# Rests of the feed-forward weights no longer stored, and one If/Else a pass in place of an If a product

**Profiler page.** The page is one execution under the profiler, slowest core; times in us unless marked ns, Lnnn a source line. Parts: engine busy times, 40 slices in busy tenths (PEclk is TensorE's granted clock), DMA queues, the critical chain, the costliest instruction groups (busy, mean ns, idle before and its releaser), DMA issues. The chain is left out here.

```text
span 4228.1 us, 51797 instructions
## 1 busy us (share of the span) xinstructions
PE 3622.5 (86%) x17261; PEld 2184.3 (52%) x17261; DVE 3335.4 (79%) x3710; ACT 2513.7 (59%) x3575; POOL 2750.5 (65%) x2024
## 2 busy tenths in 40 slices
PE   5788898989999898989998898999999898998513
PEld 3364555646464555646464554647464554646201
DVE  4514788979898887979897897979888898979694
ACT  2335566657667566657666675656656666756432
POOL 0131666768686776768586676869587676868563
PEclk8698999999999999999999999999999999999756
DMA  4630211203030211203030110203020110203000
GB/s 164 238 115 16 75 41 41 80 6 115 1 105 16 75 46 41 81 10 111 1 105 17 60 61 24 97 6 115 1 95 26 61 61 26 95 6 101 0 5 5
DMA packets 69442, 247.83 MB, mean 59 GB/s; under 512 B 9601, under 2 KB 10113, under 8 KB 68737
## 3 DMA queue, kind: packets, MB, share of 16 engines
q1 hardware_dynamic: 66816, 235.28, 16.8%
q10 hardware_dynamic: 2304, 8.39, 0.5%
HBM read 212.19 MB, written 31.46 MB: 58 GB/s over the span
## 5 line engine op out<-in xcount | busy, mean ns | idle before, releaser
L680 POOL TENSOR_TENSOR kept<-kept,hb 128x512 f32<-128x512 f32 x640 | 809.7, 1295 | 64.8 <-DVE hb L1940 64.6
L1931 DVE TENSOR_TENSOR_SCAN hb<-ps,hb 128x512 f32<-128x512 f32 x640 | 745.4, 1206 | 17.3 <-ACT ps L1388 13.0
L942 PE MATMUL ps<-hid_bhi,wring 128*128 128x512 f32 x1536 | 627.8, 409 | 71.5 <-issue 54.8
L942 PE MATMUL ps<-hid_blo,wring 128*128 128x512 f32 x1536 | 619.1, 403 | 0.0
L1388 ACT ACTIVATE ps<-kept,a_neg 128x512 f32<-128x512 f32 x640 | 423.0, 691 | 174.4 <-DVE hb L1931 174.4
L942 PE MATMUL ps<-hid_ahi,wring 128*128 128x512 f32 x1280 | 516.6, 404 | 8.1 <-POOL hid_alo L695 8.1
L648 POOL TENSOR_TENSOR kept<-kept,hb 128x1024 f32<-128x1024 f32 x128 | 300.5, 2363 | 333.2 <-DVE hb L1875 309.7
L942 PE MATMUL ps<-hid_alo,wring 128*128 128x512 f32 x1280 | 504.9, 394 | 0.0
L2003 DVE TENSOR_REDUCE room<-ps 128x4 f32<-128x2048 f32 (+3 forms) x256 | 375.9, 1489 | 154.8 <-PE ps L1118 137.3
L633 POOL TENSOR_SCALAR_AFFINE_SELECT room<-room 128x512 f32<-128x512 f32 x256 | 215.4, 854 | 369.5 <-ACT room L1595 369.4
L1940 DVE TENSOR_TENSOR hb<-hb,ps 128x512 f32<-128x512 f32 x640 | 404.5, 675 | 0.1
(11 more groups left out here) (200 smaller groups left out, 7624.8 us busy)
## 6 DMA issues: line engine op xcount, KB each, us to landing
wring<-w_hi SPq DMA_DIRECT2D x352, 512.0 KB, 3.4
kept<-in_wffn SPq DMA_DIRECT2D x22, 512.0 KB, 6.1
w_hi<-wring SPq DMA_DIRECT2D x22, 512.0 KB, 7.0
w_lo<-wrest SPq DMA_DIRECT2D x22, 512.0 KB, 5.0
xn<-in_x_fm SPq DMA_DIRECT2D x17, 512.0 KB, 3.5
out_fm<-xc ACTq DMA_DIRECT2D x16, 512.0 KB, 5.4
room<-in_wmod SPq DMA_DIRECT2D x2, 1536.0 KB, 8.2
win<-in_win SPq DMA_DIRECT2D x1, 1024.0 KB, 8.5
```

Of the source, the lines that this page charges most:

```text
L680: pool.tensor_tensor(acc[:, m, :], acc[:, m, :], hb[:, s % 8, :], ALU.add).then_inc(acc_done, 1)
L942: mm = pe.matmul(bank(bk), wring[:, r % 3, at + k * P:at + (k + 1) * P], src[i][:, k, :], start=(k == 0 and i == 0), stop=(k == K - 1 and ...
L1931: dve.tensor_tensor_scan(hb[:, s % 8, :], bank(2 + m % 2), hb[:, s % 8, :], 0.0, ALU.mult, ALU.add).then_inc(scanned, 1)
```

**Timings so far.**

- median of 3 runs: 4227.83 us (4219.31 to 4231.45)
- span of the profiled execution: 4228.1 us
- PE busy: 3622.5 us (86%)
- DVE busy: 3335.4 us (79%)
- POOL busy: 2750.5 us (65%)
- ACT busy: 2513.7 us (59%)
- DMA: 247.83 MB, mean 59 GB/s

**Reference program.**

```python
x = L0_attn_x                                  # 16 x 512 x 256, fp32
mod = (_silu(L0_c) @ L0_wmod).reshape(16, 6, 1, -1)
sa, ca, ga, sb, cb, gb = (mod[:, i] for i in range(6))      # ga, gb kept away from zero
h = _layernorm(x) * (1 + ca) + sa
x = x + ga * attention(h, Wk, Wq, Wv, Wu, ...)  # 16 heads of 16, causal, normalised q and k
h = _layernorm(x) * (1 + cb) + sb
x = x + gb * ffn(h)
# second layer: the same frame (L1_c, L1_wmod) around a selective scan and a quantised linear layer
x = x + ga * scan_block(h, ...)                # 512 channels, 16 states
x = x + gb * (dequant(x) @ dequant(w).T + bias)

def ffn(x):                                    # _tlin(x, w, s) = einsum('bsi,oi->bso', x, w) * s
    h = silu(_tlin(x, w1_w, w1_s)) * _tlin(x, w2_w, w2_s)    # 256 -> 1024
    h = gelu(_tlin(h, h1_w, h1_s))                           # 1024 -> 1024
    h = gelu(_tlin(h, h2_w, h2_s))                           # 1024 -> 1024
    return _tlin(h, w3_w, w3_s)                              # 1024 -> 256
# every ffn weight w*_w, h*_w: jax.random.randint(key, shape, -1, 2).astype(float32)
```

**Patch.** The rests are no longer stored: VectorE subtracts in place, in the stage tile, and only measures. The store of a rounded tile is issued one step sooner, the next load of the stage waits for the measurement. TensorE's pass has one If/Else around its whole feed-forward stretch (with the spreads and sums that lie in it), once with fp32 matmuls on raw tiles, once with fp32r matmuls on the stored ones. SyncE has one If/Else a pass too. The first three tiles are loaded at the end of pass 0's block. ScalarE's, VectorE's and GpSimd's orders are as they were.

```diff
-        wrest = sb("wrest", [P, 2, HM * P], F32R)
+        wraw = sb("wraw", [P, 2, HM * P])
         w_hi = nc.dram_tensor("w_hi", (FT, P, HM * P), F32).ap()
-        w_lo = nc.dram_tensor("w_lo", (FT, P, HM * P), F32).ap()
...
         def split_sync(sp):
-            for t in range(FT + 2):
+            for t in range(FT + 1):
                 if t < FT:
                     if t >= 3:
-                        sp.wait_ge(w_split, t - 2)
+                        sp.wait_ge(w_measured, t - 2)
                     sp.dma_start(stage[:, t % 3, :], a["wffn"][t]).then_inc(stage_loaded[t % 3], 16)
-                if t >= 2:
-                    r = t - 2
+                if t >= 1:
+                    r = t - 1
                     sp.wait_ge(w_rounded, r + 1)
                     sp.dma_start(w_hi[r], wring[:, r % 3, :].bitcast(F32)).then_inc(hi_stored[r % 3], 16)
-                    sp.wait_ge(w_split, r + 1)
-                    sp.dma_start(w_lo[r], wrest[:, r % 2, :].bitcast(F32)).then_inc(lo_stored[r % 2], 16)
...
         def split_act(act, t):
...
                 if t >= 3:
                     act.wait_ge(hi_stored[t % 3], 16 * (t // 3))
+                    act.wait_ge(w_split, t - 2)
                 act.activation(wring[:, t % 3, :], stage[:, t % 3, :], ACT.Copy).then_inc(w_rounded, 1)
 
         def split_dve(dve, t):
             if t < FT:
                 dve.wait_ge(w_rounded, t + 1)
-                if t >= 2:
-                    dve.wait_ge(lo_stored[t % 2], 16 * (t // 2))
-                dve.tensor_tensor(wrest[:, t % 2, :], stage[:, t % 3, :], wring[:, t % 3, :].bitcast(F32), ALU.subtract).then_inc(w_split, 1)
+                dve.tensor_tensor(stage[:, t % 3, :], stage[:, t % 3, :], wring[:, t % 3, :].bitcast(F32), ALU.subtract).then_inc(w_split, 1)
                 dve.wait_ge(w_split, t + 1)
-                dve.tensor_reduce(rest_max[:, t:t + 1], wrest[:, t % 2, :].bitcast(F32), AX.X, ALU.max,
+                dve.tensor_reduce(rest_max[:, t:t + 1], stage[:, t % 3, :], AX.X, ALU.max,
                                   apply_absolute_value=True).then_inc(w_measured, 1)
...
             with nc.Block() as block:
-                @block.sync
-                def _(sp):
-                    first_tiles(sp)
-
                 @block.vector
                 def _(dve):
+                    dve.wait_ge(w_measured, FT)
...
             if first:
                 split_sync(sp)
+                sp.wait_ge(w_split, FT)
+                first_tiles(sp)
...
-                if pre:
-                    sp.wait_ge(acc_init, since(acc_init, IM))
-                    sp.wait_ge(u_ready, since(u_ready, 2))
                 with sp.If(has_rest > 0):
-                    for r in range(2):
-                        sp.dma_start(wrest[:, r, :].bitcast(F32), w_lo[r]).then_inc(rest_loaded[r], 16)
-                for r in range(3, FT):
-                    wait_tile_used(sp, since, r - 3)
-                    sp.dma_start(wring[:, r % 3, :].bitcast(F32), w_hi[r]).then_inc(w_loaded[r % 3], 16)
-                    with sp.If(has_rest > 0):
-                        if r == 3:
-                            wait_tile_used(sp, since, 0)
-                            sp.dma_start(wrest[:, 0, :].bitcast(F32), w_lo[2]).then_inc(rest_loaded[0], 16)
-                        wait_tile_used(sp, since, r - 2)
-                        sp.dma_start(wrest[:, r % 2, :].bitcast(F32), w_lo[r]).then_inc(rest_loaded[r % 2], 16)
+                    for r in range(FT):
+                        if r >= 2:
+                            wait_tile_used(sp, since, r - 2)
+                        sp.dma_start(wraw[:, r % 2, :], a["wffn"][r]).then_inc(raw_loaded[r % 2], 16)
+                with sp.Else():
+                    for r in range(3, FT):
+                        wait_tile_used(sp, since, r - 3)
+                        sp.dma_start(wring[:, r % 3, :].bitcast(F32), w_hi[r]).then_inc(w_loaded[r % 3], 16)
...
-            def product(bk, r, at, src, K, fresh=None):
+            def wait_tile(r, exact):
+                if exact:
+                    pe.wait_ge(w_loaded[r % 3], since(w_loaded[r % 3], 16 * (r // 3 + 1)))
+                else:
+                    pe.wait_ge(raw_loaded[r % 2], since(raw_loaded[r % 2], 16 * (r // 2 + 1)))
+
+            def product(bk, r, at, src, K, exact, fresh=None):
 
                 for k in range(K):
-                    if k == K - 1:
-                        with pe.If(has_rest > 0):
-                            pe.wait_ge(rest_loaded[r % 2], since(rest_loaded[r % 2], 16 * (r // 2 + 1)))
-                            for i in range(K):
-                                if fresh is not None:
-                                    pe.wait_ge(hid_split, since(hid_split, fresh + i + 1))
-                                for part_of in src:
-                                    pe.matmul(bank(bk), wrest[:, r % 2, at + i * P:at + (i + 1) * P], part_of[:, i, :],
-                                              start=False, stop=False)
                     if fresh is not None:
                         pe.wait_ge(hid_split, since(hid_split, fresh + k + 1))
                     for i in range(2):
-                        mm = pe.matmul(bank(bk), wring[:, r % 3, at + k * P:at + (k + 1) * P], src[i][:, k, :],
-                                       start=(k == 0 and i == 0), stop=(k == K - 1 and i == 1))
+                        cols, x = slice(at + k * P, at + (k + 1) * P), src[i][:, k, :]
+                        if exact:
+                            w = wring[:, r % 3, cols]
+                        else:
+                            w, x = wraw[:, r % 2, cols], x.bitcast(F32)
+                        mm = pe.matmul(bank(bk), w, x, start=(k == 0 and i == 0), stop=(k == K - 1 and i == 1))
                 return mm
...
+            def feed_forward(exact):
+                up(0, exact)
+                up(1, exact)
...
+                mid(17, exact)
+
+            if ffn:
+                with pe.If(has_rest > 0):
+                    feed_forward(False)
+                with pe.Else():
+                    feed_forward(True)
+            else:
+                feed_forward(True)
```

More of the change, by code:

```diff
@@ L185, in build @@
         w_loaded = [sem(f"w_loaded{i}") for i in range(3)]
-        rest_loaded = [sem(f"rest_loaded{i}") for i in range(2)]
+        raw_loaded = [sem(f"raw_loaded{i}") for i in range(2)]
         hi_stored = [sem(f"hi_stored{i}") for i in range(3)]
-        lo_stored = [sem(f"lo_stored{i}") for i in range(2)]
         stage_loaded = [sem(f"stage_loaded{i}") for i in range(3)]
@@ L423, in split_sync @@
         def split_sync(sp):
-            for t in range(FT + 2):
+            for t in range(FT + 1):
                 if t < FT:
                     if t >= 3:
-                        sp.wait_ge(w_split, t - 2)
+                        sp.wait_ge(w_measured, t - 2)
                     sp.dma_start(stage[:, t % 3, :], a["wffn"][t]).then_inc(stage_loaded[t % 3], 16)
-                if t >= 2:
-                    r = t - 2
+                if t >= 1:
+                    r = t - 1
                     sp.wait_ge(w_rounded, r + 1)
                     sp.dma_start(w_hi[r], wring[:, r % 3, :].bitcast(F32)).then_inc(hi_stored[r % 3], 16)
-                    sp.wait_ge(w_split, r + 1)
-                    sp.dma_start(w_lo[r], wrest[:, r % 2, :].bitcast(F32)).then_inc(lo_stored[r % 2], 16)
             for i in range(3):
                 sp.wait_ge(hi_stored[i], 16 * len(range(i, FT, 3)))
-            for i in range(2):
-                sp.wait_ge(lo_stored[i], 16 * len(range(i, FT, 2)))
         def split_act(act, t):
@@ L512, in build @@
         for i in range(2):
-            each("ffn", 16 * len(range(i, FT, 2)), rest_loaded[i])
+            each("ffn", 16 * len(range(i, FT, 2)), raw_loaded[i])
         each("pre", 1, xd_done, xd_split, dt_exp, dt_log, dt_ready)
@@ L941, in product, with up @@
                     for i in range(2):
-                        mm = pe.matmul(bank(bk), wring[:, r % 3, at + k * P:at + (k + 1) * P], src[i][:, k, :],
-                                       start=(k == 0 and i == 0), stop=(k == K - 1 and i == 1))
+                        cols, x = slice(at + k * P, at + (k + 1) * P), src[i][:, k, :]
[4 more added lines that the diff above has]
+                        mm = pe.matmul(bank(bk), w, x, start=(k == 0 and i == 0), stop=(k == K - 1 and i == 1))
                 return mm
-            def up(n):
+            def up(n, exact):
                 if ffn:
@@ L963, in up, with mid @@
                     if n % 2 == 0:
-                        pe.wait_ge(w_loaded[r % 3], since(w_loaded[r % 3], 16 * (r // 3 + 1)))
+                        wait_tile(r, exact)
                     for i in range(2):
-                        mm = product(4 + 2 * (n % 2) + i, r, ((n % 2) * 2 + i) * DC * P, h_parts, DC)
```

(56 more changed lines are left out.)

**Predicted.** The prediction looked for the gain in pass 0's weight split, with DMA engines busy 89% and VectorE's remaining work limiting it; steady passes unchanged. Sum: 4227.8 - 12 + 0 = 4216 us, range 4202 to 4238.

**Effect.** Run time stayed within half a per cent, down by 0.31%.

Over 20 executions each, before took 4229.69 us and after 4215.57 us in the median; the ratio is 0.9969, 95% interval 0.9961 to 0.9978, about 13 us. Executions of one kernel spread wider than that (4206.9 to 4228.64 us after, 4217.88 to 4241.51 before), so the profiled pair, 4228.1 and 4209.6 us, shows 18.5 us and is one draw of each.

The account below looks back on a forecast made before the run.

Parts of the forecast that it names:

- The flag stays at "no rest": All passes: weights are small whole numbers, rests are zero, so the fp32 branch never runs and its price isn't counted.
- The skipped branches were hidden already: Steady passes, TensorE: matmuls follow a quarter-microsecond apart without a gap, so removing 34 skipped branches a pass gains 0 us.
- The long jump over the unused copy vanishes in the idle stretch ahead of up(0): Steady passes, TensorE: one added jump falls where it idles 3.5 us for the layer norm's split, costing nothing.
- The case feared: 16 passes: the jump refills TensorE's instruction stream, 2 us each, 32 us against 12, about 4248 us; slower given 0.16.
- Of ScalarE's 39.1 us of waiting for stage tiles, 25 go, and half of these reach the end: Pass 0, weight split: a third of the traffic dropped cuts ScalarE's waits by perhaps 25 us, 12 reaching the end.
- VectorE's 22 us of idle time as the cap of the gain: Pass 0, split stage: VectorE keeps 53 us of subtractions and reductions, with only 22 us idle, limiting the gain.
- Nothing moves in the steady passes, 0 us: Passes after pass 0: nothing on the critical path is removed and the jump is hidden, so the term is 0 us.

**Why the prediction came out right, and where its steps did not.**

The forecast was 4216 us, 12 us under before; measured were 4215.57 us and a ratio of 0.9969 (0.9961 to 0.9978), about 13 us. The total was met by luck: two sizes missed and made up for each other, 5.1 us in pass 0 in place of 12, and about 8 us in later passes in place of nothing.

**The main cause.** The gain comes with the changed split of the weights in pass 0, not with the branches. With the split changed alone, and all 34 Ifs a pass left in, the kernel took 4216.47 us (0.9976 of before, 0.9962 to 0.9989). With the If/Else a pass alone, and the rests still stored, it took 4227.16 us (0.9995, 0.998 to 1.0009). What pass 0 shows of the gain is 5.1 of the about 13 us: the first feed-forward matmul comes at 226.30 us in place of 231.44. The runs put these 5 us down to the traffic of the rests. From its start to the flag the split stage took 127.9 us with each rest stored once, 123.4 us in the changed kernel, which stores none, and 146.3 us with each stored twice. The other parts of the changed split don't account for it: with the stores of the rounded tiles two steps behind, as before, and no store of rests the stage took 122.8 us, and a subtraction takes 1213 ns in place and 1215 ns into a tile of its own. The store alone wasn't taken out of the kernel before, and the stage also ran at a granted clock of 0.65 before and 0.67 after; how much of the 4.5 us the clock passes on isn't known. The other 8 us come in later passes, and their cause stays open.

**The flag stays at "no rest": right.** The weights are -1, 0 and 1, and the products on raw tiles don't occur in the trace after, which has the same 17,261 matmuls.

**The skipped branches were hidden already: right.** TensorE's sequencer went from 546 compare-and-branches to 18, and steps from pass to pass in which both kernels spent the same time at the low clock, to 0.3 us, differ by 0.3 us at most, but for the one behind the turn of the kernel's loop (1.0 us). With the branches changed alone the nine such steps differ from those of before by 0.13 us at most. The Trainium skill ("Advanced Engine Details and Errata", Control Flow Timing) has a compare-and-branch at about 108 ns, so 528 of them would be, as an estimate from that page, 57 us if they lay on the path. Here they don't: the kernel with the branches changed alone gained nothing that can be measured.

**The long jump over the unused copy vanishes in the idle stretch ahead of up(0): right.** The stretch was 3.47 us before and 3.46 us after in the same pass. The forecast's reason holds too: at each of the 16 passes, before, after and with no branch at all, up(0), the first product, starts 0.10 us behind the end of GpSimd's split of the layer norm. The kernel with no branch took 4222.19 us, no less than the changed one. The case feared, 2 us at each pass and 4248 us, has no trace in any run.

**Of ScalarE's 39.1 us of waiting for stage tiles, 25 go, and half of these reach the end: mis-sized.** The wait fell by 6.3 us, to 32.8, and the first feed-forward matmul came 5.1 us sooner (231.44 to 226.30 us), not 12. The DMA share of the stage did fall, 0.89 to 0.68, and where the DMA engines had been full (share 1.01 at 379 GB/s from 95 to 126 us) it fell to 0.79. But relief there was taken for time saved in proportion. The second store of the rests costs 18.4 us, the first 4.5. In five kernels without the store ScalarE waits 30 to 34 us for loads all the same. By the program's order a load isn't issued before an earlier tile has been rounded and measured, and SyncE waits 46.6 us for roundings and 36.6 us for measurements. Storing the rounded tiles two steps behind, as before the change, only moved SyncE's wait to the measurement (65.8 us) and gave 0.6 us. Which of these waits holds the stage now stays open, as they were only taken away one at a time.

**VectorE's 22 us of idle time as the cap of the gain: wrong in kind.** With 64 of 1024 columns measured, 22.0 us of its work are gone from pass 0, and the split stage didn't shorten (123.7 against 123.4 us). VectorE is busy for 79 us of 100 there in the changed kernel, and this part of its work still isn't what holds it.

**Nothing moves in the steady passes, 0 us: missed as a term of the sum.** In the profiled pair 13.4 of 18.5 us come after pass 0, and 11.4 of these in three passes that took 239.1 to 239.2 us before and 235.0 to 235.6 after, with the same instructions. In a long pass 10.2 us of the attention ran at a granted clock of 0.50 (1.2 GHz), in a short one at 1.00 (2.4 GHz). The Trainium skill ("TensorE: Matmul & The Clock Gate", Part 1: The HAM clock gate) says that the gate's activity window runs freely and doesn't reset when a kernel starts. The traces fit it: the same work gets the low stretch in one pass and not in the next. So does the spread of about 10 us to either side among executions of one kernel.

**What stays open.** The first feed-forward matmul comes 2.6, 4.6, 5.1, 6.8 and 7.0 us sooner than before in the five traces without the store, 5.2 in the mean. Two feed-forwards later it is 0.8 to 5.9 us, 3.2 in the mean, as in two of the five these steps ran 76 and 81 us at the low clock, where before ran 62; and the kernel with the branches changed alone, whose split is as before, is 3.1 us late there. The ratios of the five, 0.9969 to 0.9989, put them 5 to 13 us under before. Of ten steady steps, the loop's turn left out, 7, 5 and 8 have the long low stretch (17 us at the low clock in the step) in the three kernels that store rests, and 4, 5, 4, 4 and 4 in the five that don't. So a few microseconds may come from passes that meet the low clock less often, but one trace a kernel doesn't show that it is more than chance, and no run shows a way in which pass 0 would bring it about.

**What to carry to other kernels.**

Here 34 skipped branches a pass cost nothing, as the matmuls around them stood 0.23 us apart with and without them: look at the spacing of the instructions on both sides of a branch before counting it as a gain. Taking out the stores of the rests, a third of the stage's traffic, gave 4.5 us of 128 although the DMA engines had been busy for 89% of its main part; ask which wait lets the next load be issued, since that wait stays. Where executions differ by as much as the change is worth, match instruction by instruction in two traces and add up the gain by stages, and check the granted clock in every stage that seems to have moved.

**What had not been expected.**

- Steady passes of identical work come in two lengths, about 235.4 and 239.1 us, by one low-clock stretch of 10.2 us in the attention (clock 0.50 against 1.00). A few of 236.3 to 236.6 us, in four of the kernels, lie between.
- TensorE's jump over a whole feed-forward's unused instructions (352 matmuls) is not to be seen: 3.46 us idle with it, 3.47 before, and the next matmul 0.10 us behind the end of what it waits for.
- The 331 GB/s at a DMA share of 0.89 of before is a mean that hides 31 us at 1.01 and 379 GB/s; with the rests stored twice the stage moved 373 GB/s at 0.96. The Trainium skill ("DMA: Bandwidth & Descriptors", Measured (HBM→SBUF, ...)) has 341 GB/s for a load of 1 MB and 425 for one of 16 MB, through another issue path; the 373 and 379 GB/s of this stage's mix of loads and stores lie between them.
